# Norm sums of a masked attention kernel: folded on VectorE by partition halves instead of by a matmul on TensorE

## The chip, the cores and the metric

One Trainium2 chip, one core. The metric is device time in microseconds (us) of the whole kernel; lower is better. In the profile PE is TensorE's matmuls, PEld its weight loads, DVE is VectorE, ACT is ScalarE, POOL is GpSimd, SP is SyncE.

## The reference

`x` is (8, 1024, 256), `adj` is a symmetric 0/1 matrix of 1024 x 1024, and the three weights are 256 x 256; all are float32. What is computed:

```python
q = einsum('bnd,ed->bne', x, Wq)
k = einsum('bnd,ed->bne', x, Wk)
v = einsum('bnd,ed->bne', x, Wv)
rel = adj.T[None] * einsum('bnd,bmd->bnm', q, k)
rel = rel / norm(rel, axis=2, keepdims=True)
out = layernorm(x + einsum('bnm,bmd->bnd', rel, v), axis=-1, eps=1e-5)
```

The change concerns the norm: for each of the 1024 rows `n` of a batch the sum over `m` of the squared masked scores.

## The kernel before, in words

**Tiles and units.** The work is cut into 16 units, two halves of 512 rows for each of the 8 batches. Scores are held transposed: a tile is 128 values of `m` on the partitions by the unit's 512 rows `n` along the free axis, so a unit has eight score tiles. Every float32 product is made of three matmuls of split operands (high x high, high x low, low x high), so each operand is split into a high and a low part. `g` is the product of Wq and Wk, made once; `project_y` applies it to x for the next unit, `scores` makes a score tile, `rel_x` accumulates the masked tile against x into `zt` (the product with Wv is taken last, in `finish`).

**One score tile's way.** PE writes it into one of four PSUM banks (`ring`). DVE multiplies it by `adj` in place (`mask`, L806). ACT copies out the high part (`rel_hi`, L509) and squares the tile (`sq`, L566). DVE subtracts to get the low part (`rel_split`, L789, result `rel_lo`), which frees the bank (`lo_done`). POOL adds the square to the unit's running sum `sqsum` (`add_square`, L711). The high and low parts then go into `rel_x` on PE.

**The norm of a unit p, in the course of unit p + 1.** `sqsum` holds, per partition and row, partial sums over the eight tiles; what is left is the sum over the 128 partitions.
- `column_sums` (L831, DVE): a 32x32 block transpose and a sum, which leaves `colsum`, 128 partitions x 16. Each quarter of 32 partitions (a quadrant) has its own share of the sum of the same 512 rows.
- `column_hi` (L838) and `column_lo` (L789), DVE: `colsum` split into two parts.
- `norms` (L404 to L411, PE): one matmul with the constant matrix `fold` adds the four quadrants and spreads the sum over all partitions, into a part of the bank `fin[1]` (`norm_out`).
- `keep_own` (L848) and `norm_squares` (L854), DVE: each quadrant keeps the columns that are its own, and adds the two parts: `normsq`, 128 x 4.
- `inverse_norm` (L698, POOL): `rnorm` is `normsq` to the power -0.5.
- `add_x` (L866, DVE): output tile times `rnorm` plus x; then the layer norm's statistics (L876, L882), `var_eps` (L886), the deviation on POOL (L703), `shift` (L892, DVE) and `normalise` (L584, ACT).

`fold` and the mask `own_quad` are built at the start by POOL (L676 to L694), and ACT rounds `fold` (L522).

**What sets the order.** Every engine's instructions are written out by hand, unit by unit, in the functions `unit` (units 1 to 14; L441 for PE, L917 for DVE) and `last` (unit 15; L468 and L966); units 2 to 13 run in a loop of four. Engines meet only at semaphores. POOL's order (L741 to L780) matters for the argument: in even units it subtracts a piece of x (`xn_lo`, L726) right behind its first `add_square`, in odd units it does so (`xt_lo`, L718) behind the second. In the last unit `inverse_norm` of unit 14 stands behind the third `add_square`. Where PE can be made to wait around the change: `finish(p, 0)` waits for both halves of `zt_lo` (L417), made by `zt_split` on DVE; `last_rel_x` (L390) waits for the low part of its tile; `scores` wait for a free bank. The two Vector instructions of `zt_split` stand between the old norm steps in DVE's order. DMAs are issued on SP's queue and, at the end, one on ACT's; none is moved.

Of the kernel before, what the change touches and what calls it, by code (L numbers as in the profile page):

```python
# [83 lines left out]
def build(nc, x, xT, adj, wqk, wvT, out):  # L84
    ctx = ExitStack()
    with ctx:  # L86
# [28 lines left out]
        g_lo = sb("g_lo", [P, KT, D], F32R)  # L115
        fold_raw = sqsum[0][:, 0:P]
        fold = sb("fold", [P, P], F32R)
        colsum = sb("colsum", [P, COLS])
        colsum_hl = sb("colsum_hl", [P, 2, COLS], F32R)
        own_quad = sb("own_quad", [P, 2 * COLS])  # L120
        own_sum = sb("own_sum", [P, 2 * COLS])
        minus_half = sb("minus_half", [P, NT])
# [25 lines left out]
        minus_half_done = sem("minus_half_done")  # L148
        fold_steps = sem("fold_steps")
        fold_done = sem("fold_done")  # L150
        quad_steps = sem("quad_steps")
        zeros_done = sem("zeros_done")
# [21 lines left out]
        colsum_done = sem("colsum_done")  # L174
        colsum_hi_done = sem("colsum_hi_done")
        colsum_lo_done = sem("colsum_lo_done")
        norm_full = sem("norm_full")
        own_kept = sem("own_kept")
        normsq_done = sem("normsq_done")
# [44 lines left out]

        norm_out = fin[1][:, 0:2 * COLS]
        scaled = sq[0][:, 0:D]
# [73 lines left out]
        def _(pe):  # L300
# [102 lines left out]

            def norms(w):  # L404
                if at(w, 0):
                    pe.wait_ge(fold_done, 1)
                else:
                    pe.wait_ge(x_added, w * NT)
                pe.wait_ge(colsum_lo_done, w + 1)
                mm(norm_out, fold[:, :], colsum_hl[:, :, :].rearrange("p h c -> p (h c)"),  # L410
                   True, True).then_inc(norm_full, 1)  # L411

            def finish(w, n):
                if at(w, LAST):
                    pe.wait_ge(zt_lo_done, w * KT + (n // 2 + 1))
                elif n == 0:
                    pe.wait_ge(zt_lo_done, w * KT + KT)  # L417
                    if at(w, 0):
                        pe.wait_ge(wv_hi_done, 1)
                        pe.wait_ge(wv_lo_done, 1)  # L420
                if n % 2 == 0 and not (at(w, 0) or at(w, LAST)):
                    pe.wait_ge(x_added, w * NT + (n + 2 - NT))
                if n == 2 and not at(w, LAST):
                    pe.wait_ge(own_kept, w + 1)
                n_ = slice(n * P, (n + 1) * P)
                o = fin_of(w, n)
                for d in range(KT):
                    mm(o, zt_hi[:, d, n_], wv_hl[:, d, 0, :], d == 0, False)
                    mm(o, zt_hi[:, d, n_], wv_hl[:, d, 1, :], False, False)
                    last = mm(o, zt_lo[:, d, n_], wv_hl[:, d, 0, :], False, d == KT - 1)  # L430
                last.then_inc(fin_full, 1)
# [9 lines left out]
            def unit(u, k):  # L441
# [8 lines left out]
                scores(u, k, 3)  # L450
                norms(p)
                rel_x(u, k, 0)
# [15 lines left out]
            def last(u, k):  # L468
# [7 lines left out]
                scores(u, k, 4)  # L476
                norms(p)
                last_rel_x(0, 0)
# [15 lines left out]
                last_rel_x(4, 1)  # L494
                norms(u)
                for m in range(5, MT):
# [10 lines left out]
        def _(act):  # L507
# [11 lines left out]
            for i in range(1, 4):  # L519
                split_xt0(i)  # L520
            act.wait_ge(fold_steps, 2 * QB)
            to_hi(fold[:, :], fold_raw).then_inc(fold_done, 1)  # L522

# [151 lines left out]
        def _(pool):  # L675
            nc.gpsimd.memset(minus_half[:, :], -0.5).then_inc(minus_half_done, 1)  # L676
            nc.gpsimd.memset(fold_raw, 0.0).then_inc(fold_steps, 1)
            nc.gpsimd.memset(own_quad[:, :], 1.0).then_inc(quad_steps, 1)

            for i, q in enumerate(range(1 - QB, QB)):  # L680
                pool.wait_ge(fold_steps, i + 1)
                nc.gpsimd.affine_select(out=fold_raw, in_=fold_raw, compare_op=ALU.not_equal,
                                        fill=1.0, base=q * QUAD, pattern=[[-1, P]],
                                        channel_multiplier=1).then_inc(fold_steps, 1)

            cols = [[0, 2 * NT], [-QUAD, QB]]
            pool.wait_ge(quad_steps, 1)
            nc.gpsimd.affine_select(out=own_quad[:, :], in_=own_quad[:, :], compare_op=ALU.is_ge,
                                    fill=0.0, base=0, pattern=cols, channel_multiplier=1).then_inc(quad_steps, 1)
            pool.wait_ge(quad_steps, 2)  # L690
            nc.gpsimd.affine_select(out=own_quad[:, :], in_=own_quad[:, :], compare_op=ALU.is_ge,
                                    fill=0.0, base=QUAD - 1, pattern=[[0, 2 * NT], [QUAD, QB]],
                                    channel_multiplier=-1).then_inc(quad_steps, 1)
            pool.wait_ge(minus_half_done, 1)  # L694

            def inverse_norm(w, kw):
                pool.wait_ge(normsq_done, w + 1)
                nc.gpsimd.tensor_tensor(rnorm[kw % 2][:, :], normsq[:, :], minus_half[:, :],  # L698
# [88 lines left out]
        def _(dve):  # L787
# [3 lines left out]
            nc.vector.memset(sq[0][:, 0:P], 0.0).then_inc(zeros_done, 1)  # L791
            nc.vector.memset(own_sum[:, :], 0.0).then_inc(zeros_done, 1)
            for i in range(4):
# [34 lines left out]
            def column_sums(w, kw):  # L828

                dve.wait_ge(added, w * ADDS + ADDS)  # L830
                nc.vector.tensor_reduce(colsum[:, :], sqsum[kw % 2][:, :].rearrange("p (c q) -> p c q", q=QUAD),  # L831
                                        AX.X, ALU.add, apply_transpose=True).then_inc(colsum_done, 1)

            def column_hi(w):
                dve.wait_ge(colsum_done, w + 1)
                if not at(w, 0):
                    dve.wait_ge(norm_full, w)
                nc.vector.tensor_copy(colsum_hl[:, 0, :], colsum[:, :]).then_inc(colsum_hi_done, 1)  # L838

            def column_lo(w):  # L840
                dve.wait_ge(colsum_hi_done, w + 1)
                to_lo(colsum_hl[:, 1, :], colsum[:, :], colsum_hl[:, 0, :]).then_inc(colsum_lo_done, 1)

            def wait_norm(w):
                dve.wait_ge(norm_full, w + 1)

            def keep_own(w):
                nc.vector.copy_predicated(own_sum[:, :], own_quad[:, :].bitcast(U32), norm_out).then_inc(own_kept, 1)  # L848

            def norm_squares(w):  # L850
                dve.wait_ge(own_kept, w + 1)
                if not at(w, 0):
                    dve.wait_ge(rnorm_done, w)
                nc.vector.tensor_reduce(normsq[:, :],  # L854
                                        own_sum[:, :].rearrange("p (h t a) -> p t h a", h=2, t=NT),
                                        AX.XY, ALU.add).then_inc(normsq_done, 1)

# [59 lines left out]
            def unit(u, k):  # L917
# [4 lines left out]
                rel_split(u, k, 0)  # L922
                column_hi(p)
                mask(u, k, 1)
                column_lo(p)
                rel_split(u, k, 1)
                zt_split(p, 0)
                mask(u, k, 2)
                zt_split(p, 1)
                rel_split(u, k, 2)  # L930
                y_split(w, kw, 0)
                mask(u, k, 3)
                wait_norm(p)
                if not at(u, 1):
                    shift_of(u - 2, k)
                keep_own(p)
                rel_split(u, k, 3)
                norm_squares(p)
                add_x(p, kp, 0)
# [26 lines left out]
            def last(u, k):  # L966
# [5 lines left out]
                rel_split(u, k, 0)  # L972
                column_hi(p)
                column_lo(p)
                zt_split(p, 0)
                mask(u, k, 2)
                rel_split(u, k, 1)
                zt_split(p, 1)
                mask(u, k, 3)
                rel_split(u, k, 2)  # L980
                mask(u, k, 4)
                rel_split(u, k, 3)
                wait_norm(p)
                keep_own(p)
                norm_squares(p)
                rel_split(u, k, 4)
# [16 lines left out]

                column_sums(u, k)
                column_hi(u)
                column_lo(u)
                zt_split_half(0)
                wait_norm(u)
                keep_own(u)
                norm_squares(u)  # L1010
                zt_split_half(1)
# [19 lines left out]
            for w in range(2):  # L1031
                for e in range(KT):
                    y_split(w, w, e)
            dve.wait_ge(zeros_done, 2)
            dve.wait_ge(quad_steps, 3)
            run_units(dve, first, unit, last)
# [26 lines left out]
```

## Time and profile before

| what | value |
|---|---|
| median of 3 runs | 459.61 us (458.38 to 459.73) |
| the profiled execution, its own time | 458.43 us |
| its span | 456.7 us |
| busy PE, DVE, ACT, POOL | 448.6, 290.7, 238.0, 255.8 us |
| mean granted TensorE clock | 0.996 of full speed |

How to read it. The span is the time from the first to the last profiled instruction. Busy time is the sum over an engine's instructions, overlaps counted once. The chain that ended last is followed back from the last instruction: at each step to what released it, or to the instruction ahead of it on its engine. A timeline row gives start, duration, engine, line, operation, what it writes and reads, and in brackets the idle time ahead of it with its releaser. Instructions on one engine overlap a little at their ends: a DVE instruction of 0.69 us lets the next go after 0.60. Most matmuls have the line of a helper, L303, and are told apart by their operands.

### The profile page before, as it was taken

The numbers are of one execution on the slowest core, as the hardware profiler recorded it, in microseconds if no ns is written. First come the engines' busy times: TensorE is split into PE (matmuls) and PEld (weight loads), VectorE is DVE, ScalarE is ACT, GpSimd is POOL, SyncE is SP. The second block draws the span as 40 slices with busy tenths as digits, with TensorE's granted clock in tenths as the row PEclk, the third lists the DMA queues.
The fourth block names the chain that finished last, engine by engine and source line by source line (L and its number), as shares of the span: only waits on it lengthen the run. The fifth ranks groups of instructions, "written<-read, shape, count | busy, mean of one in ns | idle before, by whom it ended". The sixth has DMA issues, their size and how long they took to land.

```text
span 456.7 us, 7332 instructions
## 1 busy us (share of the span) xinstructions
PE 448.6 (98%) x2204; PEld 380.4 (83%) x2204; DVE 290.7 (64%) x634; ACT 238.0 (52%) x452; POOL 255.8 (56%) x222
## 2 busy tenths in 40 slices
PE   8999999999999999999999999999999999999994
PEld 7888888888888888888888888888888888888994
DVE  3656656666566666657666676566656676565874
ACT  4755365464554655555365454654556454554643
POOL 2593556735566555655637565574646735564542
PEclk9999999999999999999999999999999999999998
DMA  6910102304032031411213121131302313020022
GB/s 246 413 69 32 47 1 98 131 5 138 0 140 94 30 108 34 150 46 46 92 46 138 46 92 46 48 136 46 115 23 92 96 42 138 2 84 10 20 74 93
DMA packets 10963, 37.72 MB, mean 83 GB/s; under 512 B 1216, under 2 KB 1728, under 8 KB 10944
## 3 DMA queue, kind: packets, MB, share of 16 engines
q1 hardware_dynamic: 10800, 37.36, 23.4%
q8 instruction: 9, 0.15, 0.1%
q10 hardware_dynamic: 144, 0.13, 0.1%
q14 instruction: 10, 0.08, 0.1%
HBM read 29.10 MB, written 8.39 MB: 82 GB/s over the span
## 4 chain that ended last, share of the span: by engine, by line
PE 96%; DMA 1%; DVE 1%; issue 0%; ACT 0%; SPq 0%; POOLq 0%; POOL 0%
PE ring L303 48%; PE zt L303 39%; PE fin L303 9%; DMA raw<-xT 1%; SPq L249 0%; POOLq L86 0%; POOL rstd L703 0%; DVE xt_lo L789 0%; ACT xt_hi L509 0%; DVE g_lo L789 0%; ACT xo L662 0%; DVE xo L866 0%; DVE stats L876 0%; DVE meanvar L882 0%; DVE var_eps L886 0%
## 5 line engine op out<-in xcount | busy, mean ns | idle before, releaser
L711 POOL TENSOR_TENSOR sqsum<-sqsum,sq 128x512 f32<-128x512 f32 x112 | 145.4, 1298 | 146.2 <-ACT sq L566 145.9
L509 ACT ACTIVATE rel_hi<-ring 128x512 fp32r<-128x512 f32 x128 | 76.6, 599 | 200.5 <-DVE ring L806 200.2
L789 DVE TENSOR_TENSOR rel_lo<-ring,rel_hi 128x512 fp32r<-128x512 f32 x128 | 88.4, 691 | 105.7 <-ACT sq L566 101.8
L303 PE MATMUL zt<-rel_hi,xn_hi 128*128 128x512 f32 (+1 forms) x272 | 103.9, 382 | 0.0
L303 PE MATMUL zt<-rel_hi,xn_lo 128*128 128x512 f32 (+1 forms) x272 | 102.6, 377 | 0.0
L303 PE MATMUL zt<-rel_lo,xn_hi 128*128 128x512 f32 (+1 forms) x272 | 102.6, 377 | 0.0
L806 DVE TENSOR_TENSOR ring<-ring,adj_sb 128x512 f32<-128x512 f32 x128 | 88.2, 689 | 20.2 <-PE ring L303 19.4
L303 PE MATMUL ring<-y_hi,xt_hi 128*128 128x512 f32 x256 | 100.0, 391 | 0.0
L303 PE MATMUL ring<-y_lo,xt_hi 128*128 128x512 f32 x256 | 100.0, 390 | 0.0
L303 PE MATMUL ring<-y_hi,xt_lo 128*128 128x512 f32 x256 | 99.6, 389 | 0.0
L566 ACT ACTIVATE sq<-ring 128x512 f32<-128x512 f32 x112 | 66.6, 595 | 0.0
L303 PEld LDWEIGHTS zt<-rel_hi,xn_hi 128*128 128x128 f32 x272 | 51.2, 188 | 9.8
L303 PEld LDWEIGHTS zt<-rel_hi,xn_lo 128*128 128x128 f32 x272 | 51.2, 188 | 9.4
L303 PEld LDWEIGHTS zt<-rel_lo,xn_hi 128*128 128x128 f32 x272 | 51.2, 188 | 9.0
L303 PEld LDWEIGHTS ring<-y_hi,xt_lo 128*128 128x128 f32 x256 | 48.1, 188 | 10.2
L303 PEld LDWEIGHTS ring<-y_hi,xt_hi 128*128 128x128 f32 x256 | 48.2, 188 | 9.1
L303 PEld LDWEIGHTS ring<-y_lo,xt_hi 128*128 128x128 f32 x256 | 48.2, 188 | 8.9
L303 PE MATMUL fin<-wv_hl,zt_hi 128*128 128x256 f32 x240 | 44.1, 281 | 0.0
L303 PEld LDWEIGHTS fin<-wv_hl,zt_hi 128*128 128x128 f32 x240 | 39.1, 190 | 2.4
L866 DVE SCALAR_TENSOR_TENSOR xo<-fin,rnorm,xo 128x256 f32<-128x256 f32 x60 | 26.9, 470 | 18.8 <-POOL rnorm L698 12.1
L726 POOL TENSOR_TENSOR xn_lo<-raw,xn_hi 128x512 fp32r<-128x512 f32 x28 | 36.3, 1295 | 0.0
L718 POOL TENSOR_TENSOR xt_lo<-raw,xt_hi 128x512 fp32r<-128x512 f32 x28 | 36.2, 1294 | 0.0
(64 smaller groups left out, 482.6 us busy)
## 6 DMA issues: line engine op xcount, KB each, us to landing
raw<-xT SPq DMA_DIRECT2D x16, 512.0 KB, 3.4
xo<-x SPq DMA_DIRECT2D x16, 512.0 KB, 3.4
out<-xo SPq DMA_DIRECT2D x15, 512.0 KB, 2.6
raw<-x SPq DMA_DIRECT2D x14, 512.0 KB, 3.3
adj_sb<-adj SPq DMA_DIRECT2D x8, 512.0 KB, 7.7
wqk_sb<-wqk SPq DMA_DIRECT2D x2, 256.0 KB, 2.8
out<-xo SPq DMA_DIRECT2D x3, 128.0 KB, 1.9
wv_raw<-wvT SPq DMA_DIRECT2D x1, 256.0 KB, 7.4
```

What stands on the lines that cost most here:

```text
L303: return nc.tensor.matmul(o, l, r, start=start, stop=stop, skip_group_check=shared)
L509: return nc.scalar.activation(dst, src, ACT.Copy)
L566: nc.scalar.activation(dst[:, :], ring[s_bank(u, k, j)][:, :], ACT.Square).then_inc(squared, 1)
L711: nc.gpsimd.tensor_tensor(sqsum[h][:, :], sqsum[h][:, :], sq[(ADDS * h + j - 1) % 2][:, :], ALU.add).then_inc(added, 1)
L718: nc.gpsimd.tensor_tensor(xt_piece(xt_lo[nb], i), raw_xt(i), xt_piece(xt_hi[nb], i).bitcast(F32), ALU.subtract).then_inc(xt_lo_done, 1)
L726: nc.gpsimd.tensor_tensor(xn_piece(xn_lo, i), raw_xn(u, i), xn_piece(xn_hi, i).bitcast(F32), ALU.subtract).then_inc(xn_lo_done, 1)
L789: return nc.vector.tensor_tensor(dst, src, hi.bitcast(F32), ALU.subtract)
L806: nc.vector.tensor_tensor(t, t, adj_sb[:, j, (k % 2) * HALF:(k % 2 + 1) * HALF], ALU.mult).then_inc(masked, 1)
L866: nc.vector.scalar_tensor_tensor(t, fin_of(w, n), rnorm[h][:, n:n + 1], t, ALU.mult, ALU.add).then_inc(x_added, 1)
```

## The change

The norm matmul, its constant matrix, its mask and the split of its operand go. DVE instead adds the quadrants by halves: `move_sums(w, 0)` copies partitions 64 to 127 of `colsum` down to partitions 0 to 63 of `moved[0]`, `fold_sums(w, 0)` adds them; `move_sums(w, 1)` and `fold_sums(w, 1)` do it once more with 32 partitions. `spread_sums` then writes `normsq` with four copies, one for each quadrant, from partitions 0 to 31 of `colsum`. POOL's wait becomes one for four counts of `normsq_done`. In DVE's `unit`, copy 0 and add 0 stand where `column_hi` and `column_lo` stood, copy 1 and add 1 stand ahead of and behind mask 2 (add 1 ahead of the second `zt_split`), and the spreading copies stand behind mask 3, where DVE had waited for the matmul. In `last`, add 0 stands behind the first `zt_split` and add 1 behind the second, for unit 14's sums, and the spreading copies stand ahead of mask 4; unit 15's own steps come after all its tiles. `finish(p, 2)` no longer waits for `own_kept`. The diff, without the declarations of buffers and semaphores and with the building of the constants cut:

```diff
-    def norms(w):
-        if at(w, 0):
-            pe.wait_ge(fold_done, 1)
-        else:
-            pe.wait_ge(x_added, w * NT)
-        pe.wait_ge(colsum_lo_done, w + 1)
-        mm(norm_out, fold[:, :], colsum_hl[:, :, :].rearrange("p h c -> p (h c)"),
-           True, True).then_inc(norm_full, 1)
-
     def finish(w, n):
...
             pe.wait_ge(x_added, w * NT + (n + 2 - NT))
-        if n == 2 and not at(w, LAST):
-            pe.wait_ge(own_kept, w + 1)
         n_ = slice(n * P, (n + 1) * P)
...
         scores(u, k, 3)
-        norms(p)
         rel_x(u, k, 0)
...
         scores(u, k, 4)
-        norms(p)
         last_rel_x(0, 0)
...
         last_rel_x(4, 1)
-        norms(u)
         for m in range(5, MT):
...
         split_xt0(i)
-    act.wait_ge(fold_steps, 2 * QB)
-    to_hi(fold[:, :], fold_raw).then_inc(fold_done, 1)
...
     nc.gpsimd.memset(minus_half[:, :], -0.5).then_inc(minus_half_done, 1)
-    nc.gpsimd.memset(fold_raw, 0.0).then_inc(fold_steps, 1)
-    nc.gpsimd.memset(own_quad[:, :], 1.0).then_inc(quad_steps, 1)
-
...
     pool.wait_ge(minus_half_done, 1)
...
     def inverse_norm(w, kw):
-        pool.wait_ge(normsq_done, w + 1)
+        pool.wait_ge(normsq_done, w * QB + QB)
         nc.gpsimd.tensor_tensor(rnorm[kw % 2][:, :], normsq[:, :], minus_half[:, :],
...
     nc.vector.memset(sq[0][:, 0:P], 0.0).then_inc(zeros_done, 1)
-    nc.vector.memset(own_sum[:, :], 0.0).then_inc(zeros_done, 1)
     for i in range(4):
...
         dve.wait_ge(added, w * ADDS + ADDS)
+        if not at(w, 0):
+            dve.wait_ge(normsq_done, w * QB)
         nc.vector.tensor_reduce(colsum[:, :], sqsum[kw % 2][:, :].rearrange("p (c q) -> p c q", q=QUAD),
...
-    def column_hi(w):
-        dve.wait_ge(colsum_done, w + 1)
-        if not at(w, 0):
-            dve.wait_ge(norm_full, w)
-        nc.vector.tensor_copy(colsum_hl[:, 0, :], colsum[:, :]).then_inc(colsum_hi_done, 1)
-
-    def column_lo(w):
-        dve.wait_ge(colsum_hi_done, w + 1)
-        to_lo(colsum_hl[:, 1, :], colsum[:, :], colsum_hl[:, 0, :]).then_inc(colsum_lo_done, 1)
-
-    def wait_norm(w):
-        dve.wait_ge(norm_full, w + 1)
-
-    def keep_own(w):
-        nc.vector.copy_predicated(own_sum[:, :], own_quad[:, :].bitcast(U32), norm_out).then_inc(own_kept, 1)
-
-    def norm_squares(w):
-        dve.wait_ge(own_kept, w + 1)
+    def move_sums(w, i):
+
+        n = P >> (i + 1)
+        if i:
+            dve.wait_ge(folded, 2 * w + 1)
+        else:
+            dve.wait_ge(colsum_done, w + 1)
+        nc.vector.tensor_copy(moved[i][0:n, :], colsum[n:2 * n, :]).then_inc(moved_done, 1)
+
+    def fold_sums(w, i):
+        n = P >> (i + 1)
+        dve.wait_ge(moved_done, 2 * w + (i + 1))
+        nc.vector.tensor_tensor(colsum[0:n, :], colsum[0:n, :], moved[i][0:n, :], ALU.add).then_inc(folded, 1)
+
+    def spread_sums(w):
+
+        dve.wait_ge(folded, 2 * w + 2)
         if not at(w, 0):
             dve.wait_ge(rnorm_done, w)
-        nc.vector.tensor_reduce(normsq[:, :],
-                                own_sum[:, :].rearrange("p (h t a) -> p t h a", h=2, t=NT),
-                                AX.XY, ALU.add).then_inc(normsq_done, 1)
+        for a in range(QB):
+            nc.vector.tensor_copy(normsq[a * QUAD:(a + 1) * QUAD, :],
+                                  colsum[0:QUAD, :].rearrange("p (t a) -> p a t", a=QB)[:, a, :]
+                                  ).then_inc(normsq_done, 1)
...
         column_sums(p, kp)
         rel_split(u, k, 0)
-        column_hi(p)
+        move_sums(p, 0)
         mask(u, k, 1)
-        column_lo(p)
+        fold_sums(p, 0)
         rel_split(u, k, 1)
         zt_split(p, 0)
+        move_sums(p, 1)
         mask(u, k, 2)
+        fold_sums(p, 1)
         zt_split(p, 1)
         rel_split(u, k, 2)
         y_split(w, kw, 0)
         mask(u, k, 3)
-        wait_norm(p)
+        spread_sums(p)
         if not at(u, 1):
             shift_of(u - 2, k)
-        keep_own(p)
         rel_split(u, k, 3)
-        norm_squares(p)
         add_x(p, kp, 0)
         add_x(p, kp, 1)
         mask(u, k, 4)
...
         column_sums(p, kp)
         mask(u, k, 1)
         rel_split(u, k, 0)
-        column_hi(p)
-        column_lo(p)
+        move_sums(p, 0)
         zt_split(p, 0)
+        fold_sums(p, 0)
         mask(u, k, 2)
         rel_split(u, k, 1)
+        move_sums(p, 1)
         zt_split(p, 1)
+        fold_sums(p, 1)
         mask(u, k, 3)
         rel_split(u, k, 2)
+        spread_sums(p)
         mask(u, k, 4)
         rel_split(u, k, 3)
-        wait_norm(p)
-        keep_own(p)
-        norm_squares(p)
         rel_split(u, k, 4)
         for n in (0, 2):
             add_x(p, kp, n)
...
         rel_split(u, k, 7)
 
         column_sums(u, k)
-        column_hi(u)
-        column_lo(u)
+        move_sums(u, 0)
+        fold_sums(u, 0)
         zt_split_half(0)
-        wait_norm(u)
-        keep_own(u)
-        norm_squares(u)
+        move_sums(u, 1)
+        fold_sums(u, 1)
+        spread_sums(u)
         zt_split_half(1)
         add_x(u, k, 0)
         tile_stats(u, k, 0)
...
     for w in range(2):
         for e in range(KT):
             y_split(w, w, e)
-    dve.wait_ge(zeros_done, 2)
-    dve.wait_ge(quad_steps, 3)
     run_units(dve, first, unit, last)
 
 
```

## Rows read from the trace of the kernel before

**Rows 1.** The page: busy time by engine (share, instructions), and the chain that ended last.
```profile
PE 448.6 (98%) x2204; PEld 380.4 (83%) x2204; DVE 290.7 (64%) x634; ACT 238.0 (52%) x452; POOL 255.8 (56%) x222
...
PE 96%; DMA 1%; DVE 1%; issue 0%; ACT 0%; SPq 0%; POOLq 0%; POOL 0%
```

**Rows 2.** The waits of PE, longest first: us in total, times, longest.
```profile
PE ring L303 <- DVE own_sum L792: 1.1, 1, 1.1
```

**Rows 3.** Timeline of PE in unit 3: start us, us, engine, line, operation, out<-in.
```profile
89.65 0.39 PE L303 MATMUL zt<-rel_hi,xn_hi 128*128 128x512 f32 x1
...
91.01 0.39 PE L303 MATMUL ring<-y_hi,xt_hi 128*128 128x512 f32 x1
...
97.81 0.18 PE L303 MATMUL fin<-colsum_hl,fold 128*128 128x32 f32 x1
...
99.32 0.39 PE L303 MATMUL fin<-wv_hl,zt_hi 128*128 128x256 f32 x2
```

**Rows 4.** Groups of instructions by line, shapes kept apart: busy us, mean ns, idle before.
```profile
L838 DVE CAST colsum_hl<-colsum 128x16 fp32r<-128x16 f32 x16 | 2.6, 165 | 0.0
```

**Rows 5.** L892 (duration min/median/max), then timelines of DVE and POOL around three collisions.
```profile
L892 DVE SCALAR_TENSOR_TENSOR shift<-meanvar,rstd x15: 149/152/815, 72.4 to 441.0; 128x4 f32<-128x4 f32 x15
...
99.91 0.81 DVE L892 SCALAR_TENSOR_TENSOR shift<-meanvar,rstd 128x4 f32<-128x4 f32 x1
...
99.42 1.29 POOL L718 TENSOR_TENSOR xt_lo<-raw,xt_hi 128x512 fp32r<-128x512 f32 x1
...
23.82 1.28 DVE L789 TENSOR_TENSOR wv_hl<-wv_raw,wv_hl 128x512 fp32r<-128x512 f32 x1
...
24.51 1.73 POOL L711 TENSOR_TENSOR sqsum<-sqsum,sq 128x512 f32<-128x512 f32 x1
...
139.63 0.21 DVE L886 TENSOR_SCALAR var_eps<-meanvar 128x4 f32<-128x4 f32 x1
...
138.51 1.30 POOL L718 TENSOR_TENSOR xt_lo<-raw,xt_hi 128x512 fp32r<-128x512 f32 x1
```

**Rows 6.** Timelines of POOL, DVE and PE's weight loads in unit 4.
```profile
122.58 1.29 POOL L711 TENSOR_TENSOR sqsum<-sqsum,sq 128x512 f32<-128x512 f32 x1 [4.22 <-ACT sq L566]
...
123.83 1.30 POOL L726 TENSOR_TENSOR xn_lo<-raw,xn_hi 128x512 fp32r<-128x512 f32 x1
...
123.13 0.68 DVE L789 TENSOR_TENSOR zt_lo<-zt,zt_hi 128x512 fp32r<-128x512 f32 x1
...
124.32 0.68 DVE L789 TENSOR_TENSOR zt_lo<-zt,zt_hi 128x512 fp32r<-128x512 f32 x1
...
126.62 0.42 PEld L303 LDWEIGHTS fin<-wv_hl,zt_hi 128*128 128x128 f32 x2
```

**Rows 7.** Timelines of DVE, POOL and PE in the last unit.
```profile
424.82 0.69 DVE L789 TENSOR_TENSOR zt_lo<-zt,zt_hi 128x512 fp32r<-128x512 f32 x1 [0.27 <-ACT zt_hi L509]
...
425.69 0.70 DVE L806 TENSOR_TENSOR ring<-ring,adj_sb 128x512 f32<-128x512 f32 x1 [0.17 <-PE ring L303]
...
428.69 0.69 DVE L806 TENSOR_TENSOR ring<-ring,adj_sb 128x512 f32<-128x512 f32 x1
...
431.74 0.88 DVE L866 SCALAR_TENSOR_TENSOR xo<-fin,rnorm,xo 128x256 f32<-128x256 f32 x2 [0.45 <-POOL rnorm L698]
...
436.20 0.69 DVE L806 TENSOR_TENSOR ring<-ring,adj_sb 128x512 f32<-128x512 f32 x1
...
438.48 0.70 DVE L806 TENSOR_TENSOR ring<-ring,adj_sb 128x512 f32<-128x512 f32 x1 [1.58 <-PE ring L303]
...
441.76 0.69 DVE L789 TENSOR_TENSOR rel_lo<-ring,rel_hi 128x512 fp32r<-128x512 f32 x1
...
425.36 1.29 POOL L711 TENSOR_TENSOR sqsum<-sqsum,sq 128x512 f32<-128x512 f32 x1 [5.40 <-ACT sq L566]
...
427.59 1.29 POOL L711 TENSOR_TENSOR sqsum<-sqsum,sq 128x512 f32<-128x512 f32 x1 [0.94 <-ACT sq L566]
...
442.51 0.39 PE L303 MATMUL zt<-rel_hi,xn_hi 128*128 128x256 f32 x1
```

More of the change, by code:

```diff
@@ L115, in build @@
         g_lo = sb("g_lo", [P, KT, D], F32R)
-        fold_raw = sqsum[0][:, 0:P]
-        fold = sb("fold", [P, P], F32R)
         colsum = sb("colsum", [P, COLS])
-        colsum_hl = sb("colsum_hl", [P, 2, COLS], F32R)
-        own_quad = sb("own_quad", [P, 2 * COLS])
-        own_sum = sb("own_sum", [P, 2 * COLS])
+        moved = [sb(f"moved{i}", [P // 2, COLS]) for i in range(2)]
         minus_half = sb("minus_half", [P, NT])
@@ L148, in build @@
         minus_half_done = sem("minus_half_done")
-        fold_steps = sem("fold_steps")
-        fold_done = sem("fold_done")
-        quad_steps = sem("quad_steps")
         zeros_done = sem("zeros_done")
@@ L174, in build @@
         colsum_done = sem("colsum_done")
[L175 to L178, printed above, removed]
+        moved_done = sem("moved_done")
+        folded = sem("folded")
         normsq_done = sem("normsq_done")
@@ L223, in zt_last @@
             return zt[c][:, :].rearrange("p (d n) -> p d n", d=KT)
-        norm_out = fin[1][:, 0:2 * COLS]
         scaled = sq[0][:, 0:D]
@@ L676, in _ @@
             nc.gpsimd.memset(minus_half[:, :], -0.5).then_inc(minus_half_done, 1)
-            nc.gpsimd.memset(fold_raw, 0.0).then_inc(fold_steps, 1)
-            nc.gpsimd.memset(own_quad[:, :], 1.0).then_inc(quad_steps, 1)
[L680 to L693, printed above, removed]
             pool.wait_ge(minus_half_done, 1)
             def inverse_norm(w, kw):
-                pool.wait_ge(normsq_done, w + 1)
+                pool.wait_ge(normsq_done, w * QB + QB)
                 nc.gpsimd.tensor_tensor(rnorm[kw % 2][:, :], normsq[:, :], minus_half[:, :],
```

## The prediction

> **What bounds the kernel now.** I read the page first: TensorE (PE) is busy for 98% of the span, and the chain that ended last is 96% PE [rows 1]. A busy PE need not be a PE that waits for nobody, so I read its waits next. It has only two in the whole run, both in the start-up; the longer is 1.1 us [rows 2]. From there on PE issues one matmul after another, and only two things move the end: how much PE has to issue, and whether somebody makes it wait for the first time. The other engines have room: VectorE (DVE) is busy 64%, GpSimd (POOL) 56% [rows 1].
>
> The sum is made against the profiled execution: 458.43 us, a span of 456.7 with 1.7 around it. The median of the runs shown is 459.61, so I add the change in time to that. 0.3% of it, about what a measurement of this kernel can tell from no change, is 1.4 us.
>
> **What leaves PE.** Fourteen norm matmuls (those for the sums of units 0 to 13) stand between blocks of 512-column matmuls. From the norm at 97.81 to the first `finish` matmul at 99.32, past one block of six, it is 1.51 us; a block of six without a norm, 89.65 to 91.01, takes 1.36 [rows 3]. So one norm costs PE 0.15 us; the pattern repeats thirteen times more, and this stretch stands for all. Bounds: nothing, if something else slows that block, and 0.18, the matmul's whole duration [rows 3]. I take 0.15, as the difference is the direct reading: 14 x 0.15 = 2.1 us less. The two norms of the last unit come below. The dropped start-up work on POOL, ScalarE (ACT) and DVE I cost at nothing: PE's start hangs on the load of xT and the matmuls after it, which the edit doesn't touch; without that cover it would be a gain.
>
> **What DVE does instead.** Per unit four small instructions go and eight come: copy 0, add 0, copy 1, add 1, four spreading copies. The nearest row is the old cast of the column sums, 128x16, 165 ns [rows 4]. No row shows a copy that changes partitions; I bound each by 0 (hidden beside its neighbours) and 0.22, a little over the cast, and take 0.17. Copy 0 and add 0 take the places of the cast and of the low half, at the same size. The spreading copies stand ahead of `rel_lo` 3, where the old chain had the sums only behind it, so `rnorm` comes no later and `add_x` follows it as before.
>
> What can hurt is a port. `shift`, with two inputs in SBUF, takes 152 ns by its median but 0.81 at 99.91, where POOL's subtraction runs from 99.42 to 100.71; it ends at 100.72, just with it. The subtraction at 23.82 on DVE takes 1.28 us, and the POOL addition issued behind it, at 24.51, takes 1.73 where 1.29 is usual: DVE waits out the POOL instruction in progress, then POOL waits for DVE. `var_eps`, with one SBUF input, ends at 139.84, beside POOL's 139.81 [rows 5]. The new adds have two SBUF inputs, the copies one and SBUF as destination; I let all of them wait for POOL.
> The Trainium skill, SBUF — State Buffer, section "Who interferes with whom", says the same: two SBUF inputs, or a copy in a two-port mode, lock out GpSimd for a whole instruction, or are locked out. The rows agree (0.81 against 0.15). Without that rule the sum would be 2.3 us less, with it 1.6.
>
> **Middle units.** In odd units POOL is idle around copy 0, add 0 and add 1; copy 1 waits for the tail of one addition, some 0.1. In even units POOL runs an addition at 122.58 and, right behind it, a subtraction at 123.83 [rows 6]. Copy 1 comes after `zt_lo` 0 (123.13, so free at 123.73 to 123.81). If it gets the gap at 123.8, add 1 waits for the subtraction, to 125.2, and `zt_lo` 1 runs from 125.2 to 125.9 instead of from 124.32. Who waits: PE's `finish`, which loads its first weights at 126.62, 126.47 with the norm gone [rows 6]. 0.6 of slack is left: nothing.
>
> **Last unit.** Here DVE is back to back and PE is close behind. Add 0 is issued 0.60 after `zt_lo` 0 at 424.82, so at 425.42; POOL has been adding since 425.36. It waits to 426.65, and mask 2 goes from 425.69 to about 426.7, 1.0 later. POOL's next addition started 1.90 after mask 2 and will again, at 428.6 [rows 7]. DVE has three instructions of 0.60 and copy 1 in between, so add 1 asks at 428.7, just behind, and waits to 429.9. Then mask 3, `rel_lo` 2 and the four copies: mask 4 at 431.7 against 428.69, 3.0 later. Behind it lie the second half of the old waits: `add_x` at 434.2 against 431.74 (2.5), mask 5 at 438.0 against 436.20 (1.8, as a wait for output tiles of 0.7 goes). The 1.58 us that mask 6 waited for PE [rows 7] takes up most of the rest: mask 6 at 438.6 against 438.48. ACT's squares are then late, and `rel_lo` 7 starts at 442.4 against 441.76: 0.6 later. It has no slack: it ended at 442.45 and PE took it up at 442.51 [rows 7]. So PE stands 0.6 longer here; the first of this unit's norms lies ahead of that and saves nothing, the second saves about 0.1 (its matmuls are 256 wide; between 0 and 0.18). The unit costs 0.5 us. Bounds: if both adds get in ahead of POOL, it gains 0.2; if the last spreading copy meets POOL's third addition (1.9 after mask 3, so at 431.8, with the copies due at 431.1 to 431.7), 1.2 more comes on top and with the longer copies it costs 1.85.
>
> **Sum.** -2.1 + 0 + 0.5 = -1.6 us: 456.8 for the profiled execution, 458.0 on the median.
>
> **The rivals.**
> A. *The forecast*, 458.0, of its own 457.5 to 458.4. Chance 0.45.
> B. *Copy 1 loses the gap in even units.* If a Vector copy from another quarter of the partitions starts only when the instruction ahead has ended, it asks at 123.81, by when POOL may have the port for the subtraction. It then ends at 125.14, mask 2 at 125.84, `zt_lo` 1 at 126.53 with add 1 in between, and PE, due at 126.47, stands 0.1. Seven even units: 0.7. Sum -0.9: 458.7. For: a difference of 0.02 us decides; against: at 23.82 the waiting DVE instruction went ahead of POOL's next. Chance 0.25.
> On B, the Trainium skill, VectorE: DVE Perf Modes, section "Two Vector instructions with no wait between them", has such a rule: an instruction whose operands start in another quadrant than the last ones did is held until all earlier Vector work is done. No row here shows it, since every operand of before starts at partition 0.
> C. *The last unit's copies meet the third addition*: -2.1 + 1.85 = -0.25, 459.4. For: some 0.1 us of room; against: at 0.17 each they are through. Chance 0.12.
> D. *The port never matters here*, since the operands are small: -2.1 - 0.2 = -2.3, 457.3. Against: `shift`, 128x4, waited [rows 5]. Chance 0.10.
> E. *Slower: copies across partitions are dear.* The place is the wait of `finish` for `zt_lo` 1 in even units. From B's -0.9 each 0.1 us more on copy 1 and on add 1 puts 0.2 on PE, seven times: at 0.33 us each the gain has become a loss of 1.4, at 0.5 one of 3.7 (463.3). Against: small instructions here take 0.15 to 0.21. Chance 0.08.
>
> **How the numbers follow.** Time 458.0, from A. Faster by over 1.4 us: D, A but for its upper end (0.40) and a little of B (0.02), 0.52. Slower: E, 0.08. The same: the rest, 0.40. The range runs from below D to above C, 456.9 to 459.8. It leaves out E and, below, little; 0.4 of it on either side is there because the runs shown lie 1.4 apart. Most of the chance has one sign.
>
> **What would show it.** PE's stretch from the start of the block behind the score matmuls to the first `finish` matmul should fall from 1.51 to 1.36, with no fold matmul, and PE should show no wait in units 1 to 14 (B or E: a wait for `zt_lo` ahead of `finish` in even units). Add 0 and add 1 of the last unit should take over 1 us each and end with a POOL addition (D: 0.17), and PE should wait some 0.6 us for `rel_lo` 7 at its end. If the copies take over 0.3 us, E is right. If the stretch stays at 1.51, the first term is wrong.

## The result, and the profile after

The changed kernel is slower: 471.81 us (median of 4 runs, 470.10 to 472.06) against 459.00 (4 runs, 457.52 to 459.73), a recorded ratio of 1.0258 with a 95% interval of 1.0233 to 1.0284 (the two medians' own quotient, 1.0279, lies inside it). The profiled execution's span is 470.0 us against 456.7.

The page after, busy time and the chain that ended last, answers to [rows 1]:

```profile
PE 450.7 (96%) x2188; PEld 377.8 (80%) x2188; DVE 312.6 (66%) x697; ACT 240.1 (51%) x451; POOL 253.0 (54%) x211
...
PE 83%; DVE 8%; issue 4%; ACT 2%; DMA 1%; SPq 0%; POOLq 0%; POOL 0%; DVEq 0%; ACTq 0%
```

PE's share of the chain fell from 96% to 83%, and DVE's rose from 1% to 8%. What PE now waits for stands in the waits after (us in total, times, longest):

```profile
PEld zt L293 <- issue: 15.8, 14, 1.9
...
PE zt L293 <- DVE zt_lo L746: 9.1, 13, 1.5
```

[rows 2] had no such line. Fourteen times, once in each of units 1 to 14, the weight load of a `zt` matmul stands, up to 1.9 us, and where a releaser was found it is `zt_lo`. Without a wait the matmul follows the one ahead by 0.23 us, its step; the even units have the longest steps, 1.58 to 1.90, but for unit 2 (below). Unit 4 after, in the timelines of DVE, POOL and the weight loads:

```profile
125.41 0.68 DVE L746 TENSOR_TENSOR zt_lo<-zt,zt_hi 128x512 fp32r<-128x512 f32 x1
126.12 1.30 DVE L799 COPY moved<-colsum 32x16 f32<-32x16 f32 x1
127.46 0.70 DVE L762 TENSOR_TENSOR ring<-ring,adj_sb 128x512 f32<-128x512 f32 x1
128.07 0.15 DVE L804 TENSOR_TENSOR colsum<-colsum,moved 32x16 f32<-32x16 f32 x1
128.15 0.67 DVE L746 TENSOR_TENSOR zt_lo<-zt,zt_hi 128x512 fp32r<-128x512 f32 x1
...
124.86 1.30 POOL L668 TENSOR_TENSOR sqsum<-sqsum,sq 128x512 f32<-128x512 f32 x1 [4.89 <-ACT sq L540]
126.11 1.29 POOL L683 TENSOR_TENSOR xn_lo<-raw,xn_hi 128x512 fp32r<-128x512 f32 x1
...
127.05 0.19 PEld L293 LDWEIGHTS ring<-y_hi,xt_lo 128*128 128x128 f32 x1
129.13 0.19 PEld L293 LDWEIGHTS zt<-rel_hi,xn_hi 128*128 128x128 f32 x1 [1.90 <-issue]
```

Copy 1 is issued at 126.12, a hundredth behind POOL's subtraction, and ends with it: 1.30 us for a copy of 32 x 16. From the start of one `zt_lo` to the start of the other it is 2.74 us; in [rows 6] it is 1.19. And the weights that wait are not those of `finish`: they are the first of `rel_x(u, 0)`. In odd units POOL has nothing behind its addition, and the copy takes 0.16; unit 3 after:

```profile
97.58 0.68 DVE L746 TENSOR_TENSOR zt_lo<-zt,zt_hi 128x512 fp32r<-128x512 f32 x1
98.29 0.16 DVE L799 COPY moved<-colsum 32x16 f32<-32x16 f32 x1
98.48 0.70 DVE L762 TENSOR_TENSOR ring<-ring,adj_sb 128x512 f32<-128x512 f32 x1
99.09 0.15 DVE L804 TENSOR_TENSOR colsum<-colsum,moved 32x16 f32<-32x16 f32 x1
99.17 0.67 DVE L746 TENSOR_TENSOR zt_lo<-zt,zt_hi 128x512 fp32r<-128x512 f32 x1
...
99.22 0.19 PEld L293 LDWEIGHTS ring<-y_hi,xt_lo 128*128 128x128 f32 x1
99.96 0.19 PEld L293 LDWEIGHTS zt<-rel_hi,xn_hi 128*128 128x128 f32 x1 [0.56 <-issue]
```

Here it is 1.59 from `zt_lo` to `zt_lo`, and PE's step is 0.55. The copy starts when `zt_lo` 0 has ended (98.26), not 0.60 after its start, and mask 2 in turn starts when the copy has ended (98.45): the two overlaps of about 0.1 us that neighbours have elsewhere are gone.

In unit 2, alone of the even units, copy 1 took 0.16 us, and it was add 1 that waited for the end of the subtraction:

```profile
69.96 0.16 DVE L799 COPY moved<-colsum 32x16 f32<-32x16 f32 x1
70.76 0.56 DVE L804 TENSOR_TENSOR colsum<-colsum,moved 32x16 f32<-32x16 f32 x1
...
69.95 1.33 POOL L683 TENSOR_TENSOR xn_lo<-raw,xn_hi 128x512 fp32r<-128x512 f32 x1
...
72.13 0.19 PEld L293 LDWEIGHTS zt<-rel_hi,xn_hi 128*128 128x128 f32 x1 [1.06 <-issue]
```

It is 2.00 us from one `zt_lo` to the other, and PE's step is 1.05.

Where the 13.3 us of span are: from the first `finish` matmul of unit 1 to that of the last unit it is 397.4 us (45.28 to 442.66) against 385.5 (44.25 to 429.75), so 11.9 of them lie in fourteen steps of a unit. The rest is 1.0 ahead and 0.4 behind. Of the 1.0, 0.7 is a later start of the `project_y` matmuls (8.82 against 8.08), which differs from execution to execution (last section), and 0.3 is unit 1's own wait.

### The profile page after: what moved, and what is told of

The parts are those of the page before. It is cut to its first block, busy times and chain, and to the rows that moved or that the text cites. A ratio compares the mean times of both kernels' runs of the same rounds, so it can differ in the third digit from the quotient of the medians.

```text
span 470.0 us, 7299 instructions
## 1 busy us (share of the span) xinstructions
PE 450.7 (96%) x2188; PEld 377.8 (80%) x2188; DVE 312.6 (66%) x697; ACT 240.1 (51%) x451; POOL 253.0 (54%) x211
## 4 chain that ended last, share of the span: by engine, by line
PE 83%; DVE 8%; issue 4%; ACT 2%; DMA 1%; SPq 0%; POOLq 0%; POOL 0%; DVEq 0%; ACTq 0%
PE ring L293 39%; PE zt L293 36%; PE fin L293 9%; DVE zt_lo L746 3%; DVE moved L799 1%; DMA raw<-xT 1%; DVE ring L762 1%; DVE rel_lo L746 1%; ACT sq L540 1%; DVE colsum L804 1%; DVE xo L824 0%; ACT rel_hi L485 0%; DVE stats L834 0%; SPq L239 0%; DVE meanvar L840 0%
## 5 line engine op out<-in xcount | busy, mean ns | idle before, releaser
L293 PE MATMUL fin<-wv_hl,zt_lo 128*128 128x256 f32 x120 | 34.0, 283 | 0.0
```

The source lines that it names most:

```text
L293: return nc.tensor.matmul(o, l, r, start=start, stop=stop, skip_group_check=shared)
```

## The experiments

**The theory**: `rel_x(u, 0)` may not overwrite the `zt` banks before `zt_lo` 1 has read them (L371 of the kernel before), and copy 1 and add 1 stand ahead of `zt_lo` 1. Two things make them long: the port shared with POOL, and the hold on a copy that changes partitions (it starts only when the instruction ahead has ended, and the one behind it only when the copy has). **The main rival**: DVE has too much work, wherever it stands.

**e1: the pair behind.**

```diff
 zt_split(p, 0)
-move_sums(p, 1)
 mask(u, k, 2)
-fold_sums(p, 1)
 zt_split(p, 1)
+move_sums(p, 1)
+fold_sums(p, 1)
 rel_split(u, k, 2)
```

> The changed kernel with copy 1 and add 1 of units 1 to 14 moved behind the second zt_split; nothing else differs. Theory (place): PE waits at rel_x(u, 0), which may not overwrite the zt banks before zt_lo 1 is done, and copy 1 and add 1 stand ahead of that. Behind it they fall into DVE's idle time ahead of rel_lo 2. The waits go: the step ahead of the second matmul of rel_x(u, 0) falls from 0.55 (odd) and 1.6 to 1.9 (even) to 0.23, and the time is before - 2.1 (norm matmuls) + 0.5 (last unit) = 457.4 us. Rival (amount): the four instructions more per unit, the spreading copies above all, overload DVE wherever they stand: over 468 us.

Measured: 459.08 us, 0.9987 of before (0.9976 to 0.9998). The same instructions in another place cost 12 us less, so the amount of work is not it. But 457.4 was expected, and a unit takes 27.49 us on the mean where the kernel before took 27.53: most of the norm matmul's 0.15 stayed out. It stayed out in the even units of the loop, 2 to 12, with 27.51 to 27.63; odd ones and unit 14 take 27.41 to 27.44. e8 and e10 take that up.

**e2: POOL's subtraction ahead** of the first addition in even units.

```diff
+if not odd:
+    split_xn(u, k, 1)
 add_square(u, k, 1)
-if not odd:
-    split_xn(u, k, 1)
 add_square(u, k, 2)
```

> The changed kernel with POOL's subtraction xn_lo 1 of even units put ahead of the first addition of squares, so that nothing stands behind that addition when copy 1 asks for the port. Theory (port): copy 1 falls from 1.30 to 0.16 us in even units, the PE step there falls from 1.6 to 1.9 us to the odd units' 0.55; the seven even steps sum to 11.9 now and to 3.9 then, so 8 us less: 463.8 us. Rival (amount of DVE work): no change, 471.8.

Measured: 471.24, 1.0246 (1.0222 to 1.0270): no change, and yet not for the rival's reason. Copy 1 does take 0.16 now, but the subtraction runs earlier and meets copy 0, one step ahead on the same way. Unit 4, DVE and POOL:

```profile
124.84 1.08 DVE L799 COPY moved<-colsum 64x16 f32<-64x16 f32 x1
...
124.60 1.28 POOL L683 TENSOR_TENSOR xn_lo<-raw,xn_hi 128x512 fp32r<-128x512 f32 x1 [1.99 <-ACT xn_hi L485]
```

The meeting had moved, and the run decided nothing.

**e9: the subtraction behind** the second addition instead.

```diff
 add_square(u, k, 1)
-if not odd:
-    split_xn(u, k, 1)
 add_square(u, k, 2)
+if not odd:
+    split_xn(u, k, 1)
```

> The changed kernel with POOL's subtraction xn_lo 1 of even units put behind the second addition of squares. The earlier try, with it ahead of the first addition, only moved the meeting from copy 1 to copy 0, which then took 1.08 us. Here POOL is idle at copy 0, and nothing stands behind the first addition at copy 1. Theory (port): copy 1 takes 0.16 in even units too, the PE step there is the odd units' 0.55 in place of 1.6 to 1.9, 8 us less in all: 463.7. Rival (the even units' excess has another cause, such as the order of ACT): 471.5.

Measured: 464.52, 1.0118 (1.0102 to 1.0133). The two copies and two adds all take 0.15 to 0.17 in the middle units; PE's step in even units is 0.50 to 0.78, close to the odd units' 0.55. Unit 4, DVE and the weight load:

```profile
125.50 0.16 DVE L799 COPY moved<-colsum 32x16 f32<-32x16 f32 x1
...
127.37 0.19 PEld L293 LDWEIGHTS zt<-rel_hi,xn_hi 128*128 128x128 f32 x1 [0.76 <-issue]
```

The seven even steps sum to 4.7 us, against 11.9 in the changed kernel. So the meeting with the subtraction, at copy 1 or, in unit 2, at add 1, was worth some 7 of the 12.8 us between the medians.

**e3: copy 1 without a change of partitions.**

```diff
-nc.vector.tensor_copy(moved[i][0:n, :], colsum[n:2 * n, :])
+nc.vector.tensor_copy(moved[i][0:n, :], colsum[0:n, :] if i else colsum[n:2 * n, :])
```

> The changed kernel with copy 1 reading partitions 0 to 31 in place of 32 to 63, so that it changes no partitions (the sums then leave out two quadrants and count two twice). Theory (hold): a copy that starts on another quadrant than the one ahead of it starts only at its end, and the next one again; without that, odd units' zt_lo 1 comes 0.2 us sooner, seven times, and in even units copy 1 asks 0.1 sooner and may get the port ahead of the subtraction, which is worth from 0.2 up to 0.8 each: 465 to 469 us. Rival (no hold; a copy is a copy): 471.8.

Measured: 465.14, 1.0113 (1.0089 to 1.0137). Unit 4, DVE and POOL:

```profile
125.57 0.68 DVE L746 TENSOR_TENSOR zt_lo<-zt,zt_hi 128x512 fp32r<-128x512 f32 x1
126.17 0.17 DVE L799 COPY moved<-colsum 32x16 f32<-32x16 f32 x1
126.26 0.68 DVE L762 TENSOR_TENSOR ring<-ring,adj_sb 128x512 f32<-128x512 f32 x1
126.86 0.73 DVE L804 TENSOR_TENSOR colsum<-colsum,moved 32x16 f32<-32x16 f32 x1
127.52 0.67 DVE L746 TENSOR_TENSOR zt_lo<-zt,zt_hi 128x512 fp32r<-128x512 f32 x1
...
126.28 1.29 POOL L683 TENSOR_TENSOR xn_lo<-raw,xn_hi 128x512 fp32r<-128x512 f32 x1
```

The copy starts 0.60 after `zt_lo` 0, as any neighbour does, a tenth ahead of the subtraction, and gets the port; the mask follows 0.09 after it. Now it is add 1 that waits out the subtraction, 0.73. In odd units PE's step is 0.30 to 0.33 in place of 0.55. (Some 0.5 us of the gain is the last unit's, where add 1 no longer met POOL either.) The hold is real, and in even units it decides the race.

**e4: the kernel before, plus an idle pair** on buffers of its own.

```diff
 zt_split(p, 0)
+idle_copy(p)
 mask(u, k, 2)
+idle_add(p)
 zt_split(p, 1)
```

> The kernel before, norm matmul and all, with an idle pair of the size of copy 1 and add 1 (32 x 16, the copy from the second quadrant) on buffers of its own, placed around mask 2 of units 1 to 14. Theory (place): the pair alone makes the loss; PE waits for zt_lo 1 until the same moment whether the norm matmul stands ahead of the wait or not, so it hides in the wait: 470 to 472 us. Rival (amount, or the spreading copies): 0.2 us a unit at most, 459 to 462.

Measured: 469.90, 1.0232 (1.0204 to 1.0260). The pair alone makes nearly the whole loss, with the norm matmul, the old chain and no spreading copy.

**e8: only the matmul off.** `keep_own` takes the split sums instead of their total.

```diff
-norms(p)
...
-nc.vector.copy_predicated(own_sum[:, :], own_quad[:, :].bitcast(U32), norm_out).then_inc(own_kept, 1)
+nc.vector.copy_predicated(own_sum[:, :], own_quad[:, :].bitcast(U32),
+                          colsum_hl[:, :, :].rearrange("p h c -> p (h c)").bitcast(F32)).then_inc(own_kept, 1)
```

> The kernel before with nothing but the norm matmul taken out (keep_own then takes the split sums in place of their total, so the sums over quadrants are left out; every DVE instruction stays in its place). Theory (no slack): PE comes to rel_x(u, 0) 0.15 us sooner and waits there for zt_lo 1, which comes as before; it keeps 0.04 a unit: two units 55.0 us, 458.6 to 458.9 in all. Rival (the forecast's first term, free for the taking): 0.15 a unit, 457.0 to 457.2.

Measured: 457.45, 0.9966 (0.9954 to 0.9977). This expectation missed: a unit takes 27.40 us in most cases, and 27.50 to 27.51 in units 4, 8 and 12, and the gain is 1.7, close to the forecast's first term of 2.1. Two first `finish` matmuls of units that follow each other, 27.40 apart:

```profile
72.41 0.28 PE L301 MATMUL fin<-wv_hl,zt_hi 128*128 128x256 f32 x1
...
99.81 0.28 PE L301 MATMUL fin<-wv_hl,zt_hi 128*128 128x256 f32 x1
```

So the slack at `rel_x(u, 0)` just holds in most units when the matmul alone goes, and something in e1 had used it up.

**e10: e1, with copy 0 reading partitions 0 to 63.**

```diff
-nc.vector.tensor_copy(moved[i][0:n, :], colsum[n:2 * n, :])
+nc.vector.tensor_copy(moved[i][0:n, :], colsum[n:2 * n, :] if i else colsum[0:n, :])
```

> The kernel with the pair behind zt_lo 1 (e1), with copy 0 reading partitions 0 to 63 in place of 64 to 127 (the sums then leave out two quadrants and count two twice). The kernel with only the norm matmul off takes 27.42 us a unit, e1 27.49; in e1 mask 1 comes 0.12 later after rel_lo 0 (0.92 against 0.80), and copy 0 is the one instruction between. Theory (hold of copy 0): without a change of partitions mask 1 is back at 0.80, a unit takes 27.42, and the time is 0.9 us below e1: 458.2. Rival (the rest is from add 0, or from the pair behind): as e1, 459.1.

Measured: 458.21, 0.9980 (0.9971 to 0.9989), and 27.43 us a unit as in e8, unit for unit. (The intervals of e1 and e10 overlap; it is the units' lengths that tell them apart.) The timeline of DVE in unit 3 of e10, then of e1: with the change of partitions mask 1 follows `rel_lo` 0 by 0.92, without it by 0.80.

```profile
92.31 0.69 DVE L746 TENSOR_TENSOR rel_lo<-ring,rel_hi 128x512 fp32r<-128x512 f32 x1 [0.61 <-ACT sqsum L540]
92.92 0.16 DVE L799 COPY moved<-colsum 64x16 f32<-64x16 f32 x1
93.11 0.70 DVE L762 TENSOR_TENSOR ring<-ring,adj_sb 128x512 f32<-128x512 f32 x1
```

```profile
92.75 0.69 DVE L746 TENSOR_TENSOR rel_lo<-ring,rel_hi 128x512 fp32r<-128x512 f32 x1 [0.61 <-ACT sqsum L540]
93.47 0.17 DVE L799 COPY moved<-colsum 64x16 f32<-64x16 f32 x1
93.67 0.70 DVE L762 TENSOR_TENSOR ring<-ring,adj_sb 128x512 f32<-128x512 f32 x1
```

The hold of copy 0 alone, 0.12 us on the way to `zt_lo` 1, had used up e1's slack.

**e5: `zt_lo` first, and e6: the last unit too.** e5 changes `unit`, e6 makes the last unit's order alike as well.

```diff
 fold_sums(p, 0)
+move_sums(p, 1)
+fold_sums(p, 1)
+zt_split(p, 0)
 rel_split(u, k, 1)
-zt_split(p, 0)
-move_sums(p, 1)
-mask(u, k, 2)
-fold_sums(p, 1)
 zt_split(p, 1)
+mask(u, k, 2)
 rel_split(u, k, 2)
```

```diff
 move_sums(p, 0)
-zt_split(p, 0)
 fold_sums(p, 0)
+move_sums(p, 1)
+fold_sums(p, 1)
+zt_split(p, 0)
 mask(u, k, 2)
 rel_split(u, k, 1)
-move_sums(p, 1)
 zt_split(p, 1)
-fold_sums(p, 1)
 mask(u, k, 3)
```

> The changed kernel with units 1 to 14 in another order on DVE: copy 1 and add 1 directly behind add 0, in DVE's idle time ahead of rel_lo 1; then zt_lo 0, rel_lo 1, zt_lo 1, mask 2. The last unit stays as in the changed kernel. Theory (no slack): with the pair only moved behind, zt_lo 1 came when it came in the kernel before, which left PE some 0.1 us once the norm matmul was gone, so PE took back only 0.04 of 0.15 us a unit. Here zt_lo 1 comes 1.2 us sooner, PE's steps at rel_x(u, 0) are all 0.23, two units take 54.77 us, and the whole gain shows: 459.35 - 2.1 + 0.5 (last unit) = 457.8 us, 0.997 of before. Rival (the norm matmul was worth less than 0.15, so there is nothing more to get): 459.0, two units 55.0.

> As e5, and in the last unit both copies and both adds stand directly behind one another ahead of zt_lo 0, where POOL is idle. Theory (port in the last unit): no add there takes over 0.25 us, PE's step of 0.64 at the last tile of the first half (waiting for rel_lo 7) goes back to 0.12, so 0.5 to 0.6 less than e5: 457.2 us, 0.995 of before. Rival (the last unit's half microsecond is not from the adds): as e5, 457.8.

Measured: e5 457.81, 0.9974 (0.9963 to 0.9985); e6 457.22, 0.9961 (0.9948 to 0.9974). Both came within 0.1 us of what was expected. In both a unit takes 27.40 and PE waits for no `zt_lo`. In unit 3 of e6 add 0, copy 1 and add 1 stand in DVE's idle time, which is still 0.69 long behind them:

```profile
93.74 0.16 DVE L804 TENSOR_TENSOR colsum<-colsum,moved 64x16 f32<-64x16 f32 x1
93.93 0.16 DVE L799 COPY moved<-colsum 32x16 f32<-32x16 f32 x1
94.12 0.16 DVE L804 TENSOR_TENSOR colsum<-colsum,moved 32x16 f32<-32x16 f32 x1
94.98 0.69 DVE L746 TENSOR_TENSOR zt_lo<-zt,zt_hi 128x512 fp32r<-128x512 f32 x1 [0.69 <-ACT zt_hi L485]
```

e6 beats both kernels: 3.9 thousandths faster than before, with all eight new instructions in each unit.

**e7: the order of e5 in the kernel before**, norm matmul and all.

```diff
+zt_split(p, 0)
 rel_split(u, k, 1)
-zt_split(p, 0)
-mask(u, k, 2)
 zt_split(p, 1)
+mask(u, k, 2)
 rel_split(u, k, 2)
```

> The kernel before, norm matmul and all, with only the order of e5 for zt_lo: zt_lo 0, rel_lo 1, zt_lo 1, mask 2 in units 1 to 14. Theory: PE waited for nobody there, so nothing changes: 459.35. Rival (the order is a gain of its own, and e5 owes its time to it): as much below 459.35 as e5 is.

Measured: 459.21, 1.0013 (1.0002 to 1.0024). The order is no gain of its own; e5 and e6 have theirs from the matmul.

## Why the prediction was wrong

**What held.** The norm matmul's price: 0.15 was forecast; it is 0.13 a unit in e6 (27.53 to 27.40) and 0.11 in e8. The port: small copies and adds between SBUF buffers wait for the end of a POOL instruction that is ahead of them (1.30 us here). The Trainium skill, SBUF — State Buffer, section "Who interferes with whom", says this of a copy in a two-port mode. The copy's 1.30 agrees; in which mode it ran no run shows. In odd units of the changed kernel the four spreading copies met POOL as well, 1.40 us together at 102.21; the prediction had not costed that, and no wait of PE follows from it. The last unit: both adds met POOL, at 1.25 and 1.09 us, and the spreading copies (0.72 for four) got through, by a hair: they ended at 444.58, and the third addition started at 444.54. Rival C was kept out by luck as much as by the sum. PE then stood at `rel_lo` 7, by a step of 0.64 where a step is 0.12. These rows of after, DVE and PE in the last unit, answer to [rows 7]:

```profile
438.36 1.25 DVE L804 TENSOR_TENSOR colsum<-colsum,moved 64x16 f32<-64x16 f32 x1
441.64 1.09 DVE L804 TENSOR_TENSOR colsum<-colsum,moved 32x16 f32<-32x16 f32 x1
...
455.30 0.28 PE L293 MATMUL zt<-rel_hi,xn_lo 128*128 128x256 f32 x1
455.94 0.38 PE L293 MATMUL zt<-rel_hi,xn_hi 128*128 128x256 f32 x1 [0.36 <-DVE rel_lo L746]
```

e6 took that back: 0.6 us less than e5, by the order in the last unit alone.

**The step that failed** is the one on the middle units: "Who waits: PE's `finish`, which loads its first weights at 126.62, 126.47 with the norm gone [rows 6]. 0.6 of slack is left: nothing." The first to wait for `zt_lo` 1 is not `finish`. It is `rel_x(u, 0)`, one block earlier, which writes the banks that `zt_lo` reads; its line, L371, stood in the kernel, and its weight load in the trace of before, unit 4:

```profile
125.12 0.19 PEld L303 LDWEIGHTS fin<-colsum_hl,fold 128*128 128x128 f32 x1
125.35 0.19 PEld L303 LDWEIGHTS zt<-rel_hi,xn_hi 128*128 128x128 f32 x1
```

`zt_lo` 1 ended at 125.00 [rows 6]. From there to this load it was 0.35 us, and with the norm matmul gone, whose place at 125.12 `rel_x` takes, 0.12; to the load of `finish` 1.6 and 1.5. And the release takes a part of that: where the load waited in the kernel after, it followed the end of `zt_lo` 1 by 0.11 to 0.12 us in odd units, by 0.21 to 0.22 in units 2, 6 and 10 and by 0.31 to 0.32 in units 4, 8 and 12. Why these differ isn't shown; it is in units 4, 8 and 12 that e8 lost its 0.1 us. So there was next to no slack, and what the pair adds beyond it is on PE's path, in each of fourteen units. The price can be read for the prediction's own two cases. Unit 2 is its case A, copy 1 in the gap: `zt_lo` 1 came when it was forecast, 2.0 us after `zt_lo` 0, and PE was 0.8 late (1.05 in place of 0.23; e3, with copy 1 in the gap in every even unit, has 1.0 to 1.1 in the loop). The other even units are case B, late by 1.4 to 1.7, and the odd ones 0.3. Even with case A throughout, an estimate from these steps is seven times 0.8 and seven times 0.3, 7.7 us, against a forecast gain of 1.6.

**The race.** In the even units but unit 2, copy 1 lost the gap, as rival B had it, against the forecast's case A. e3 shows why: without the change of partitions the copy asks a tenth sooner and gets the port. The Trainium skill, VectorE: DVE Perf Modes, section "Two Vector instructions with no wait between them", gives the rule: an instruction whose operands start in another quadrant than the last ones is held until all earlier Vector work has finished. The runs agree: the copy at 98.29 behind `zt_lo`'s end at 98.26, the mask at 98.48 behind the copy's end at 98.45. But B's price rested on the same wrong waiter, 0.7 us where e9 puts the meeting with the subtraction at some 7.

**The slower rival** E had the right sign and the wrong mechanism: it put the loss on dear copies, and a copy that met nobody took 0.16 to 0.17, as the old cast. What e9 leaves above the kernel before, 5.2 us, is the pair ahead of `zt_lo` 1 with no port wait at copy 1, including the last unit's half microsecond.

## What to carry to other kernels

Before costing an edit at nothing on the strength of a slack, look for everybody who waits for the work behind it, also those who only want to overwrite its source; the first of them sets the slack, not the one that reads the result. On an engine with idle time the place of a small instruction counts for more than its duration: the same eight instructions made the kernel 12.8 us slower in one order and in another left a gain of 1.9. When one of two engines that share a port is moved out of the other's way, check what else it meets there.

## What was not expected of the hardware

A copy that reads from other partitions can cost its neighbours: at copy 1 two overlaps of about 0.1 us, its own and that of the instruction behind (1.59 from `zt_lo` to `zt_lo` in odd units after, 1.39 in e3), beside its 0.16; at copy 0 it was 0.12 (e1 against e10). Where a semaphore held a weight load, the second matmul behind it was late as well: its step was 0.30 to 0.31 in place of 0.23 each time, so a wait of PE cost some 0.08 us beyond its length. Behind the short norm matmul of before, where PE waits for nobody, the same step is 0.32, and this makes up most of what that matmul cost. And the executions differ at their start: the first `project_y` matmul began between 8.08 and 9.50 us in these profiles, with the landing of the first loads (ACT's first `xt_hi`, which waits for it, started at 6.91 in the trace of before and at 8.33 in e3's, the two extremes). That may be why the profiled execution of the kernel before (458.43) lies below its medians of 459.0 to 459.4; the others of its executions have no trace, so this isn't shown.
